# Gated attention with a routed feed-forward: the eight gate steps issued in every third slot ahead of the last stage

**Profile.** How to read it: one execution, slowest core, us unless ns; L and a number is a source line. 1 busy time by engine, 2 the same in 40 slices (tenths; PEclk the granted TensorE clock), 3 DMA queues, 4 the chain that set the end, 5 groups by cost and what they waited for, 6 DMA issues and landing times.

```text
span 933.1 us, 28140 instructions
## 1 busy us (share of the span) xinstructions
PE 871.8 (93%) x11264; PEld 499.4 (54%) x11265; DVE 787.8 (84%) x1149; ACT 683.6 (73%) x1421; POOL 248.2 (27%) x256
## 2 busy tenths in 40 slices
PE   4866999998999999999999999899999999999996
PEld 2523444443454444445444444499999944444453
DVE  7988999997999999999999999844444499998773
ACT  4700888785888888888888888855555588877873
POOL 5771000002777200000000000022222267777300
PEclk9955999998999999999999999999999999998998
DMA  9997803037825032130303123022222151111051
GB/s 206 295 383 287 131 22 71 3 71 270 221 77 124 24 73 40 34 72 4 70 5 72 31 44 70 22 67 66 65 66 65 52 116 35 33 40 48 4 141 43
DMA packets 55471, 83.08 MB, mean 89 GB/s; under 512 B 9665, under 2 KB 32742, under 8 KB 55254
## 3 DMA queue, kind: packets, MB, share of 16 engines
q1 hardware_dynamic: 45192, 52.96, 24.0%
q0 software_dynamic: 9680, 28.26, 9.2%
q10 hardware_dynamic: 490, 0.29, 0.1%
HBM read 46.55 MB, written 34.93 MB: 87 GB/s over the span
## 4 chain that ended last, share of the span: by engine, by line
PE 74%; DVE 15%; DMA 4%; SPq 3%; issue 2%; POOL 1%; ACT 1%; DVEq 0%; ACTq 0%
PE ps L1199 26%; PE ps L1150 17%; DVE row_max L926 9%; PE ps L1128 9%; PE ps L1290 7%; PE ps L1299 7%; PE ps L1113 5%; SPq L466 3%; DVE w_sb L794 1%; DMA k_dram<-attn 1%; DMA qf<-max_dram 1%; DMA max_dram<-max_rows 1%; PE ps L1219 1%; PE ps L1283 1%; PE ps L1174 1%
## 5 line engine op out<-in xcount | busy, mean ns | idle before, releaser
L673 ACT ACTIVATE work<-ps 128x512 f32<-128x512 f32 x1024 | 555.3, 595 | 124.0 <-PE ps L1113 81.0
L926 DVE TENSOR_REDUCE row_max<-ps 128x1 f32<-128x1024 f32 x512 | 612.9, 1220 | 33.3 <-PE ps L1113 23.7
L1128 PE MATMUL ps<-kf,qf 60*128 60x512 bf16 (+4 forms) x1536 | 345.3, 321 | 16.4 <-DVE attn L785 8.2
L1150 PE MATMUL ps<-qf,kf 63*128 63x512 bf16 (+4 forms) x1536 | 338.5, 311 | 9.7 <-DMA qf<-max_dram 9.2
L1199 PE MATMUL ps<-work,vg 128*32 128x256 f32 x4096 | 330.0, 394 | 3.9 <-issue 3.4
L1150 PEld LDWEIGHTS ps<-qf,kf 63*128 63x128 bf16 x1536 | 92.0, 94 | 218.6 <-ACT work L673 178.6
L1113 PE MATMUL ps<-ahead_sb,diag 64*128 64x64 f16 x2560 | 194.2, 191 | 0.0
L1113 PEld LDWEIGHTS ps<-ahead_sb,diag 64*128 64x128 f16 x2560 | 160.3, 96 | 47.5 <-issue 3.9
L601 POOL DMA_DIRECT2D slot_y<-slot_out x71 | 38.4, 541 | 399.0 <-DVE slot_out L1039 398.8
L1128 PEld LDWEIGHTS ps<-kf,qf 60*128 60x128 bf16 x1536 | 106.5, 95 | 51.1 <-DVE row_max L926 22.8
L718 ACT ACTIVATE work<-ps,bias_cols 128x128 f32<-128x128 f32 x284 | 81.2, 368 | 61.9 <-PE ps L1290 61.9
(11 more groups left out here) (155 smaller groups left out, 469.2 us busy)
## 6 DMA issues: line engine op xcount, KB each, us to landing
qf<-q_dram SPq DMA_DIRECT2D x64, 192.0 KB, 5.2
kf<-k_dram SPq DMA_DIRECT2D x32, 192.0 KB, 6.0
vg<-v_dram SPq DMA_DIRECT2D x16, 384.0 KB, 7.4
slot_x<-picked POOLq DMA_DIRECT2D x1, 4608.0 KB, 15.3
slot_in<-slot_x SPq DMA_DIRECT2D x71, 64.0 KB, 1.8
slot_y<-slot_out POOLq DMA_DIRECT2D x71, 64.0 KB, 1.8
xn<-in_L_attn_x SPq DMA_DIRECT2D x8, 512.0 KB, 6.5
w_sb<-in_L_ffn_w POOLq DMA_DIRECT2D x2, 2048.0 KB
```

Source lines behind the costliest of these rows:

```text
L673: nc.scalar.activation(probs[:, slot % 2, h], ps[:, t % T_BANKS, :], ACT.Exp).then_inc(exp_done, 1)
L926: reduce(row_max[:, r % 2, h, qt % QT:qt % QT + 1], ps[:, pair(u):pair(u) + 2, :].rearrange("p b q -> p (b q)"), AX.X, ALU.max).then_inc(s ...
L1128: i = mm(bank[:, a - first:z - first], q[:, BEFORE if past else AFTER, :], kf[rows, hg, h // 2, a:z], start=n == 0, stop=n == len(parts_of ...
L1150: i = mm(bank[:, a - first:z - first], keys, qf[rows, hg, h // 2, AFTER if past else BEFORE, a:z], start=n == 0, stop=n == len(parts_of) - ...
```

**Starting point.**

| what | value |
|---|---|
| median of three runs | 933.48 us (932.45 to 936.99) |
| profiled execution: its own time, its span | 934.83 us, 933.1 us |
| TensorE, VectorE, ScalarE, GpSimd busy | 93%, 84%, 73%, 27% of the span |
| granted TensorE clock, mean | 0.964 |
| one tanh piece, 128x512 (L701) | mean 0.640 us |
| one multiply-add piece, 128x512 (L965) | mean 0.681 us |
| first and last tanh piece start | 880.99 us, 905.62 us |

**Task.**

```
x    = layernorm(x)                        # (4, 1024, 128); called xn below
s    = attention(xn)                       # 16 heads of 8, ALiBi bias, softmax, then @ Wout + bout
f    = moe(layernorm(xn)) + xn             # 8 experts, two chosen per row, weighted
g    = silu(f)
out  = x_before_norm + s * g
```

**Modification.** Piece n of the gate is issued in slot 219 + 3n (n from 0 to 7, so slots 219 to 240) where it was issued in slot 242 + n. The multiply-add of a piece stays one slot behind its tanh. What is computed, and the sizes, stay.

```
         FREE_AT = ALL_SLOTS - LEAD
+        GATES_APART = 3
+        GATES_FROM = FREE_AT - GATES_APART * (GATES - 1) - 2
...
         def gate_at(slot):
 
-            return slot - FREE_AT if 0 <= slot - FREE_AT < GATES else None
+            n, between = divmod(slot - GATES_FROM, GATES_APART)
+            return n if between == 0 and 0 <= n < GATES else None
```

**Forecast.** The prediction took VectorE as the fullest engine where the gates go, its row maxima filling 50.4 of 60 us. Sum: 933.5 + 4.7 + 4 + 0.5 - 0.6 = 942.1 us; predicted 942 us, range 936.5 to 948.5 us.

**Effect.** Change in run time: +0.83%.

The kernel with the change takes 941.36 us (median of six runs, 940.81 to 943.35) against 933.03 us before (six runs, 931.27 to 936.99): ratio 1.0083, 95% interval 1.0065 to 1.0100, slower by about 8 us.

A forecast was written before the change was run, and what follows sets the result against it.

The forecast's parts named there:

- the price of this wait: At piece 6, ScalarE waits for the end of GpSimd's last group; with the stage 3 us or more late, +0.5 us.
- VectorE's queue: Where the gates go, eight multiply-adds of 0.68 us mostly lengthen VectorE's queue, 0.7 us going into idle time: +4.7 us.
- the way to a gain: Row maxima don't pace the slots, gates sink into idle time, last stage sheds eight tanhs: 928.4 us; faster by over 0.5%: 0.07.
- The term for meeting GpSimd: Piece 2, piece 5 and the maxima's split of slots 233 and 234 fall among GpSimd's tensor operations: +4 us.
- The last stage gave back: In the last stage the moved work lies mostly under waits; only the first tanh seems to hold an exp: -0.6 us.

**Why the total was right and its parts were not.**

The prediction said 942 us, slower with a chance of 0.77; the kernel took 941.36 us against 933.03 us. The direction and the size came out, but the sum was made of the wrong terms: one was far too small, one far too large, and that they nearly cancelled is luck.

**The main cause is a wait.** The gate of the last batch needs the feed-forward result that GpSimd finishes at about 872 us. Its first tanh, that of piece 6 in slot 237, is reached by ScalarE at about 868 us. ScalarE works in order, so the tanh that waits holds the exps behind it, the score banks stay full, and TensorE stops. The changed kernel was profiled twice. In the second profile ScalarE waited 4.50 us and TensorE 4.33 us, and the stretch from slot 233 to 240 took 24.38 us against 17.68 us: 6.70 us more. Most of what is left of it after the wait, 2.37 us (6.70 - 4.33), was lost while TensorE ran slower behind the wait: from 870 to 880 us the granted clock was 0.66, a mixture of the 1.2 and the 2.4 GHz level, where before it was 1.00, and eight value matmuls took 1.08 us in place of 0.64 us. The first three groups of value matmuls behind the wait began 2.19 and 2.08 us apart (874.51, 876.70 and 878.78 us), where the same three began 1.23 and 1.17 us apart before (869.14, 870.37 and 871.54 us): 1.87 us of the 2.37. Moving only piece 6 two slots later, behind the end of GpSimd's work, brought the kernel from 942.20 to 935.72 us. Moving only the tanhs early, with every multiply-add in its old place, gave 939.99 us and a wait of 5.19 us: this loss needs no multiply-add at all.

**The step that failed: the price of this wait.** The prediction did name it, and put it at 0.5 us, since it took the stage to be 3 us or more late by then. In the second profile the stage wasn't late: at slot 233 it was only 0.67 us behind before (858.66 against 857.99 us), so nearly the full distance to GpSimd's end was waited out, and the clock behind it was not in the sum at all. The term measured 6.7 us, and the 6.5 us between the two times with piece 6 in its place and two slots later (942.20 and 935.72 us) confirm its size.

**The term that was too large: VectorE's queue.** Forecast was +4.7 us, eight multiply-adds of 0.68 us less 0.7 us of idle time. The stretch from slot 217 to 225, with pieces 0 and 1, took 21.05 or 21.06 us in each of the six profiles that have early tanhs, also in the one with no early multiply-add, and 20.99 us in the two without: 0.07 us for two pieces. With pieces 5, 6 and 7 moved to slots 238, 239 and 240, and so all eight multiply-adds still ahead of the last stage, the kernel took 935.42 us, ratio 1.0023 to before; with GpSimd's four tensor operations for the last batch cut to one tile of eight, 935.39 us, 1.6 us more than the kernel before with the same cut. So the eight early pieces, tanhs and multiply-adds together, with whatever they still meet, cost about 2 us. VectorE was not as full as its busy time said. Row maxima back to back are recorded as 1.22 us each but overlap: six in a row took 6.87 us, so their starts lie 1.13 us apart ((6.87 - 1.22) / 5), and two of them take up 2.26 us. Three slots of the kernel before, told by their value matmuls, took 7.32 us (863.05 to 870.37 us), 2.44 each. That leaves 0.18 us in a slot and 0.54 us in the three slots between two pieces, for a multiply-add behind which the next maximum begins 0.60 us after it began (819.93 and 820.53 us). The rows of before pointed the same way: 3.9 us of idle time ahead of 42 maxima are 0.19 us for the two maxima of a slot, not 0.15, and so 0.56 us for three slots. The prediction let less than 0.1 us of idle time bear on each piece. The nearest to full was TensorE, busy for 11.74 of the 12.00 us from 864 to 876 us before. So the first half of what the prediction gave as the way to a gain, that the gates sink into idle time, came true where they met nothing.

**The term for meeting GpSimd** (+4 us) was right as a mechanism, but its size hung on when the stage came. A multiply-add that began while GpSimd ran a tensor operation stayed open until 0.55 us after that operation's end: it lasted 2.62 us in the first profile of the changed kernel, with TensorE waiting 2.09 us behind it, and 2.08 us with piece 6 alone moved, with TensorE waiting 1.31 us. In the second profile of the changed kernel it began 0.33 us earlier than GpSimd, took 0.68 us, and GpSimd's operation took 2.11 us in place of 1.90. The Trainium skill's page "SBUF — State Buffer", section "Who interferes with whom", says that a VectorE instruction with two SBUF inputs and a GpSimd instruction that reads SBUF exclude each other for a whole instruction, and that the order of issue decides who waits. By that rule the trace agrees in both orders, with these four durations; and the row maxima, which the same section leaves out of the contention, kept their 1.22 us beside GpSimd's operations.

**The two costs stand in for each other.** In the first profile of the changed kernel slots 192 to 217 ran 3.8 us longer than before, which the seven other profiles of this study don't show, though no gate stands there; why is not known. ScalarE then came to piece 6 too late to wait, while piece 5 met GpSimd's operations, and so did a small 128x16 VectorE operation that splits the row maxima (1.34 us where it takes 0.16); slots 233 to 240 took 22.24 us against 17.68 us before, 4.56 us more. So the forecast of 4 us held about in the profile in which the stage came as late as the prediction assumed, but its lateness didn't come from the gates, as the prediction had it. Yet from GpSimd's last end to the end of the span it was 68.3 us in that profile (873.39 to 941.7) and 68.2 us in the other one (872.67 to 940.9), against 61.7 us before (871.44 to 933.1). A late start and an early one came to the same distance from GpSimd's last batch.

**The last stage gave back less still than the little that was forecast.** From the VectorE reciprocal behind slot 240 to VectorE's last copy of a turned attention output it took 50.11 us in both profiles of the changed kernel and 50.26 us before, 0.15 us less; 0.6 us was forecast. The gates had mostly lain under waits for TensorE there: VectorE's wait for the same projection grew from 0.70 to 1.29 us when the multiply-add ahead of it was gone.

**What stays open:** the 1.5 us or so that remain when piece 6 alone is moved (ratio 1.0016, interval 1.0001 to 1.0032) were not taken apart further. The meeting at piece 5 explains about 1.4 us of them in the profile of that run (19.07 against 17.68 us), but with pieces 5 to 7 in slots 238 to 240, where the multiply-add of piece 5 was held for 1.25 us and the stretch from slot 233 to 240 took 18.08 us, the ratio, 1.0023, was no smaller. The stretch from slot 225 to 233, where small VectorE operations meet GpSimd's third group in every profile, varied between 22.7 and 26.1 us from profile to profile, more than that rest.

**What to carry to other kernels.**

Before work is moved forward in an in-order queue, set beside each piece the time at which its operand is ready and the time at which the queue will reach it; a fixed distance between the pieces took seven of eight past that test, and the one that failed cost nearly everything. Price such a wait by what stands behind it, here the engine that feeds on the queue and the lower clock that can follow once it has stood, and don't let another guessed delay cancel it. And ask first what the place that is relieved can give: where its work lies under waits, emptying it returns next to nothing.

**What the runs showed of the hardware that was not expected.**

- After TensorE had stood for 4.33 and 5.02 us, its granted clock was 0.66 and 0.72 over the 10 us from 870 us on, and eight value matmuls took 1.08 us in place of 0.64 us. After the wait of 2.09 us in the first profile of the changed kernel a group of them took 1.08 us too, after the wait of 1.31 us with piece 6 moved they kept 0.64 us.
- Recorded durations of VectorE's instructions overlap when they follow each other closely: row maxima recorded as 1.22 us began 1.13 us apart.
